# Moving a layer normalization from VectorE to ScalarE in the blend stage of a graph network kernel

## What was changed

The two VectorE operations that wrote `(v - mean) * rstd` into `b_x1` are gone. GpSimd forms `b_off = -mean * rstd` after the reciprocal root, and ScalarE writes `v * rstd + b_off` into the same two parts of `b_x1`, between its exponential and its copies out of PSUM. The semaphore of the reciprocal root now counts two per block. VectorE waits for ScalarE's reads before it writes a slot of `b_v` or of the statistics again.

```diff
--- before.py
+++ after.py
@@ -252,6 +252,7 @@
         b_r = cut_b(2 * D).rearrange("p (s d) -> p s d", s=2)
         stat = sb("stat", [P, TURN, 6])
         mv = sb("mv", [P, TURN, 4])
+        b_off = sb("b_off", [P, TURN])
 
 
         wt = cut(TURN * PAIR * WR, True).rearrange("p (s k d) -> p s k d", s=TURN, k=PAIR)
@@ -556,6 +557,10 @@
                 if there(b):
                     wait(pool, s_bmv, 3 * (b + 1))
                     g.tensor_tensor(mv[:, s, 3:4], mv[:, s, 2:3], half[:, 0:1], ALU.pow).then_inc(s_brstd, 1)
+                    wait_apart(pool, s_brstd, 2 * b + 1)
+                    wait_apart(pool, s_bx1, 2 * (b - 3))
+                    g.tensor_scalar(b_off[:, s:s + 1], mv[:, s, 0:1], mv[:, s, 3:4], -1.0, ALU.mult, ALU.mult
+                                    ).then_inc(s_brstd, 1)
 
             steps(pool, NB, 2, 0, step_b)
 
@@ -689,6 +694,14 @@
                 if there(b + 1):
                     wait(act, s_bm, b + 2)
                     a.activation(b_e[:, n, :], b_e[:, n, :], ACT.Exp, scale=-1.0).then_inc(s_be, 1)
+                if there(b - 1):
+                    wait(act, s_brstd, 2 * b)
+                    wait(act, s_bst[m], landed(b - 5, m) if there(b - 5) else 0)
+                    a.activation(b_x1[:, m, 0:MUL], b_v[:, m, 0:MUL], ACT.Identity, scale=mv[:, m, 3:4],
+                                 bias=b_off[:, m:m + 1]).then_inc(s_bx1, 1)
+                    a.activation(b_x1[:, m, MUL:D].rearrange("p (d u) -> p d u", d=3),
+                                 b_v[:, m, MUL:D].rearrange("p (u d) -> p d u", d=3), ACT.Identity,
+                                 scale=mv[:, m, 3:4], bias=b_off[:, m:m + 1]).then_inc(s_bx1, 1)
                 if there(b - 2):
                     maps = PS[:, 3 + s % 2, :].rearrange("p (j m u) -> p j m u", j=2, m=2)
                     wait(act, s_by, b - 1)
@@ -1227,9 +1240,10 @@
 
 
             def step_b(b, s, there):
-                n, m = (s + 1) % TURN, (s - 1) % TURN
+                n = (s + 1) % TURN
                 if there(b + 1):
                     hs4 = b_h[:, n, :].rearrange("p (h c) -> p h c", h=H)
+                    wait(dve, s_bx1, 2 * (b - 2))
                     wait_apart(dve, s_bt, 2 * (b + 2))
                     v.tensor_tensor(hs4, hs4, rden[:, ds(b + 1, 1), :].rearrange("p o (h c) -> p (o h) c", c=1
                                                                                  ).to_broadcast([P, H, C]),
@@ -1246,16 +1260,11 @@
                     wait(dve, s_belu, b + 1)
                     v.scalar_tensor_tensor(b_v[:, s, :], b_v[:, s, :], 0.0, b_e[:, s, :], ALU.max, ALU.add
                                            ).then_inc(s_bs, 1)
-                if there(b - 1):
-                    wait(dve, s_brstd, b)
-                    wait(dve, s_bst[m], landed(b - 5, m) if there(b - 5) else 0)
-                    normalized(b_x1[:, m, 0:MUL], b_v[:, m, 0:MUL], m).then_inc(s_bx1, 1)
                 if there(b):
                     wait(dve, s_bs, b + 1)
+                    wait(dve, s_brstd, 2 * (b - 3))
+                    wait(dve, s_bx1, 2 * (b - 3))
                     v.bn_stats(stat[:, s, :], b_v[:, s, :]).then_inc(s_bmv, 1)
-                if there(b - 1):
-                    normalized(b_x1[:, m, MUL:D].rearrange("p (d u) -> p d u", d=3),
-                               b_v[:, m, MUL:D].rearrange("p (u d) -> p d u", d=3), m).then_inc(s_bx1, 1)
                 if there(b):
                     mean_and_variance(s, b, s_bmv)
                     variance_plus_eps(s, b, s_bmv)
```

## What the kernel has to compute

```python
def _layernorm(x, axis=-1, eps=1e-05):
    m = jnp.mean(x, axis=axis, keepdims=True)
    v = jnp.var(x, axis=axis, keepdims=True)
    return (x - m) / jnp.sqrt(v + eps)

# end of the first layer
out = agg.reshape(N, H * C) + bias
out = out + x @ skip_W
out = jax.nn.elu(out)

# between the layers
x = _layernorm(x + first_layer(x, ...), axis=-1)
x = _layernorm(x + second_layer(x, ...), axis=-1)
# the second layer begins with xs @ w1_s, xs @ wsc_s, and the same for the three vector parts
```

## The kernel as it stood

| | |
|---|---|
| median of 3 runs | 7575.7 us (7555.63 to 7640.68) |
| the profiled execution | 7561.33 us |
| its span | 7559.6 us |
| TensorE (PE) busy | 7040.1 us, 93% of the span |
| VectorE (DVE) busy | 5218.3 us, 69% |
| GpSimd (POOL) busy | 4758.7 us, 63% |
| ScalarE (ACT) busy | 3727.3 us, 49% |

### One profiled run, no edit

How to read it: one execution, slowest core, us unless ns; L and a number is a source line. 1 busy time by engine, 2 the same in 40 slices (tenths; PEclk the granted TensorE clock), 3 DMA queues, 4 the chain that set the end, 5 groups by cost and what they waited for, 6 DMA issues and landing times.

```text
span 7559.6 us, 216885 instructions
## 1 busy us (share of the span) xinstructions
PE 7040.1 (93%) x46518; PEld 4956.5 (66%) x46519; DVE 5218.3 (69%) x17200; ACT 3727.3 (49%) x11167; POOL 4758.7 (63%) x4057
## 2 busy tenths in 40 slices
PE   6898989899999998888999999999999999999976
PEld 5555555555555555555777777777777777777764
DVE  3667666666666667798666666666666666666678
ACT  2444444444444444444555555555555555555532
POOL 3555555555555555454777777777777777777778
PEclk8889999989988889988999999999999999999999
DMA  5667777767766667644888888888888888888888
GB/s 179 175 183 198 198 197 198 197 188 194 196 184 186 186 186 194 182 154 139 134 134 135 133 134 134 134 134 134 134 135 133 134 134 134 134 134 134 135 229 299
DMA packets 1213482, 1244.72 MB, mean 165 GB/s; under 512 B 216576, under 2 KB 1124737, under 8 KB 1213345
## 3 DMA queue, kind: packets, MB, share of 16 engines
q0 software_dynamic: 328176, 468.28, 40.9%
q1 hardware_dynamic: 885266, 776.00, 33.4%
HBM read 641.49 MB, written 602.17 MB: 165 GB/s over the span
## 4 chain that ended last, share of the span: by engine, by line
PE 73%; issue 11%; SPq 6%; POOL 3%; DVE 3%; DMA 1%; another core or an unknown queue 1%; ACT 1%; DVEq 0%; POOLq 0%; ACTq 0%
PE PS L920 22%; PE PS L938 11%; PE PS L843 10%; PE PS L953 7%; PE PS L835 6%; PE PS L964 5%; PE PS L864 2%; SPq L396 2%; PE PS L968 2%; PE PS L860 2%; DVE big L1152 1%; PE PS L787 1%; PE PS L876 1%; SPq L403 1%
## 5 line engine op out<-in xcount | busy, mean ns | idle before, releaser
L573 POOL DMA_INDIRECT part<-arena,c_idx x1664 | 2600.1, 1563 | 1126.8 <-ACT arena L732 807.9
L534 POOL DMA_INDIRECT big<-h_tab,big x1664 | 1661.5, 998 | 1271.0 <-PE PS L843 859.8
L920 PEld LDWEIGHTS PS<-arena 128*128 128x128 f32 x13312 | 1616.3, 192 | 509.3 <-issue 497.7
L920 PE MATMUL PS<-arena 128*128 128x128 f32 x13312 | 1845.1, 282 | 1.9 <-DVE arena L1321 1.8
L718 ACT COPY arena<-PS 128x512 f32<-128x512 f32 x1664 | 973.7, 585 | 1224.5 <-PE PS L920 900.5
L1152 DVE TENSOR_TENSOR big<-big,PS 128x260 f32 x1664 | 701.3, 421 | 905.1 <-PE PS L843 817.1
L843 PE MATMUL PS<-big 128*128 128x260 f32 x3328 | 1089.3, 439 | 201.3 <-DVE big L1152 150.0
L1282 DVE TENSOR_TENSOR arena<-PS,srcF 128x256 f32<-128x256 f32 x832 | 353.1, 424 | 1150.2 <-PE PS L968 549.7
L843 PEld LDWEIGHTS PS<-big 128*128 128x128 f32 x3328 | 576.6, 201 | 667.3 <-issue 574.8
L835 PE MATMUL PS<-arena 64*128 64x256 f32 x3328 | 1004.7, 425 | 5.7 <-issue 5.3
L938 PE MATMUL PS<-arena,w2m 128*64 128x128 f32 (+1 forms) x6656 | 903.3, 392 | 0.5 <-ACT arena L718 0.4
(11 more groups left out here) (179 smaller groups left out, 9937.8 us busy)
## 6 DMA issues: line engine op xcount, KB each, us to landing
w_tab<-big SPq DMA_DIRECT2D x416, 520.0 KB
arena<-w_tab SPq DMA_DIRECT2D x1664, 130.0 KB
part<-arena SPq DMA_DIRECT2D x1664, 32.1 KB
ot_tab<-big SPq DMA_DIRECT2D x416, 128.0 KB
arena<-ot_tab SPq DMA_DIRECT2D x416, 128.0 KB
arena<-part SPq DMA_DIRECT2D x392, 128.5 KB, 3.5
big<-h_tab,big POOLq DMA_INDIRECT x1664
part<-arena,c_idx POOLq DMA_INDIRECT x1664
```

The source lines that it names most:

```text
L534: pool.indirect_dma_start(hg[:, s, k, :], None, h_tab, bass.IndirectOffsetOnAxis(ap=sidx[:, s, k:k + 1], axis=0)).then_inc(s_hg[s], 16)
L573: pool.indirect_dma_start(part[q], bass.IndirectOffsetOnAxis(ap=c_idx[:, s, k:k + 1], axis=0), o_cmb[:, s, k, :], None, compute_op=ALU.add ...
L920: last = mm(PS[:, T_BANK[k], j * P:(j + 1) * P], mid[:, m % 2, k, 2 * j:2 * j + 2, :].rearrange("p c u -> p (c u)"), same[:, m, k, :], sta ...
```

## Measured

About level: a run takes 0.42% more time than it did.

The kernel after takes 7619.16 us (median of 38 runs), the kernel before in the same comparison 7584.03 us (38 runs). The ratio is 1.0042, with a 95% interval of 1.0025 to 1.0059: the change costs about 32 us (0.42% of 7584).

What follows compares the result with a forecast made beforehand. The prediction took a closing loop through ScalarE and VectorE as the bound: 0.89, 0.70, 0.80 and 1.56 us make 3.95 us a step instead of 4.17, about 22 us gained over 98 steps: 7552 us, range 7500 to 7605 us.

Steps and rivals of the forecast that it cites:

- VectorE's removed work: Blend stage: two L1226 operations leave VectorE, 0.81 us a step; over 98 steps 79 us, the most that could be gained.
- the loop through ScalarE: Blend stage: from VectorE's L1244 through ScalarE and back, it had slack and now closes, so not all 79 us come.
- The sum of that loop: Blend stage, one step: four parts add up to 3.95 us instead of 4.17, about 22 us gained over 98 steps.
- the forecast's first part: Blend stage: from the end of VectorE's L1244 to the end of ScalarE's exponential, 0.89 us.
- the new pair: The two new ScalarE operations after the exponential: bounded by 0.42 us each, estimated at 0.70 us for both.
- first copy, to VectorE's subtraction: ScalarE's two copies and the hand-over, from L695 to the start of VectorE's L1269: 0.80 us.
- VectorE's stretch from the subtraction to the next sum: VectorE from the start of L1269 to the end of the next L1244: 1.56 us.
- GpSimd has room for one more operation: Blend stage: GpSimd's 289 operations average 0.73 us; 210.31 us plus 71 us stays below 417.
- one way to a loss: Blend stage: late GpSimd offset, strided-read ScalarE operations over 0.5 us each; loop about 4.5 us, kernel near 7610 us.
- the next floor: Blend stage: TensorE, busy 338.10 us or 3.45 us a step, stops a shorter loop from reaching VectorE's 3.36 us.

## Afterwards

### Why the prediction was wrong

The prediction forecast a gain of about 22 us, 7552 us in all, and the kernel lost about 32 us. **The cause of the loss: the two new ScalarE operations stand between ScalarE's exponential and its two copies, so they lie in a loop in which ScalarE and VectorE wait for each other, and they hold 0.87 us of every step there.** With nothing changed but their place, behind the copies, the step fell from 4.53 to 3.81 us (4.16 before the change), and the kernel took 0.9955 of the time before instead of 1.0042.

- The prediction said that VectorE's removed work, 0.81 us a step, is only a ceiling, and that the loop through ScalarE closes and takes part of it away. As a mechanism that was right, though VectorE's own work was only 3.90 us of a step (381.94 us over 98), and the subtraction already waited 0.15 us for ScalarE's second copy. With VectorE's two operations put back as unread work beside ScalarE's, 1.22 us a step, the step stayed at 4.51 us: after the change, VectorE's amount of work does not set the pace (in part because the added work took over VectorE's slow moments beside GpSimd, told below).
- The sum of that loop was the step that failed: 3.95 us forecast, 4.54 us measured. The measured figures are means over the steps in which TensorE's granted clock was 1.00 throughout, 31 of the 90 middle steps (before: 65). The parts are worked out from the starts in the timeline; the forecast's first part ran to the end of the exponential, the measured one to the start of the new pair, some 0.1 us earlier:

| part of the loop, us | forecast | before | after |
|---|---|---|---|
| end of the sum, to the new pair | 0.89 | | 0.92 |
| the new pair, to the first copy | 0.70 | | 0.87 |
| first copy, to VectorE's subtraction | 0.80 | | 0.76 |
| subtraction, to the end of the next sum | 1.56 | 1.85 | 1.99 |
| sum | 3.95 | | 4.54 |

- The term most mis-sized was VectorE's stretch from the subtraction to the next sum. The forecast took 1.56 us from a single step of the timeline; the mean over the kernel before was 1.85 us, and would have brought the sum to 4.24 us, no gain against 4.16. After the change it was 1.99 us. In that stretch an operation that takes 0.41 us when GpSimd is idle can take 0.83, and its length goes with which of the two engines started first. The rows show it for the ELU's first operation (L1253) beside GpSimd's two operations of 256 columns (L551, L555), columns start (us), duration (us), engine, line, operation:

```profile
3395.20 0.41 DVE L1253 SCALAR_TENSOR_TENSOR arena<-arena 128x256 f32<-128x256 f32 x1
3395.22 0.97 POOL L555 TENSOR_TENSOR arena<-arena,big 128x256 f32<-128x256 f32 x1 [0.23 <-POOL arena L551]
...
3398.82 0.85 POOL L551 TENSOR_TENSOR arena<-arena 128x256 f32<-128x256 f32 x1
...
3399.11 0.83 DVE L1253 SCALAR_TENSOR_TENSOR arena<-arena 128x256 f32<-128x256 f32 x1
```

- Over the 98 steps of the kernel after, L1253 averaged 0.41 us in the 11 in which its row overlaps none of GpSimd's and 0.64 us in the other 87. Among these it took 0.41 us in all 41 in which L555 began 0.02 to 0.04 us after it (L555 itself then took 0.96 to 0.98 us instead of some 0.72), and 0.61 to 0.95 us in all 44 in which L551 or L555 was already running. In the other 2 GpSimd was at an operation of one column, and it took 0.42. The Trainium skill, page "SBUF — State Buffer", section "SBUF: two separate sides", says that a VectorE operation with two inputs in SBUF and a GpSimd operation that reads SBUF share a port pair; whichever starts first has it for the whole instruction, and the other blocks. The trace agrees (0.41 us where VectorE was first, 0.61 to 0.95 us where it was not); no run here takes GpSimd's overlapping work away.
- The second was the new pair: 0.70 us forecast from a ScalarE operation of 256 columns (0.42 us), 0.87 us measured. The narrow operations are not cheaper than the wide Relu: 425 ns for 64 columns and 627 ns for 192, of which the next operation's start hides a part. With one contiguous operation of 256 columns in place of the pair, it took 585 ns, and the step was 3.92 us. The Trainium skill, page "ScalarE: Activation LUTs", section "What ACT_TABLE_LOAD costs", gives 186 ns plus 0.833 ns a column, and about 93 ns for each per-partition operand; two such operands make 425, 532 and 585 ns (estimates from that page). The trace agrees at 64 and 256 columns to the nanosecond; the 192 columns read with a stride of three took 627 ns, 95 more than the page's figure.
- The pair's 0.87 us did not lengthen the step by 0.87 us, because the loop had slack: before the change VectorE's subtraction began 0.66 us after the end of the second copy, after it 0.14 us (the same steps). The forecast had that right in kind.
- That GpSimd has room for one more operation was right. Without the offset and its wait the step was 4.62 us, not shorter.
- The prediction named one way to a loss: a late offset and over 0.5 us for each ScalarE operation, with a loop of about 4.5 us and 7610 us for the kernel. Its figures came, 4.53 us and 7619 us, but its reason was half right: the strided operation took 0.63 us, the narrow one 0.43, and the offset was not waited for.
- The prediction took TensorE's 3.45 us a step as the next floor. That floor is no fixed amount: the same operations kept TensorE busy for 374 us at a granted clock of 0.79 (after) and for 306 us, 3.13 a step, at 0.96 (the pair behind the copies). No run came down to it.
- TensorE's clock, 0.79 instead of 0.87 in the stage, does not explain the loss: the steps at a granted clock of 1.00 grew from 4.08 to 4.54 us, by 0.46, and all middle steps from 4.18 to 4.57, by 0.39.

### What to carry to other kernels

Work taken from the busiest engine can be worth nothing where it comes back inside a hand-over between that engine and another: draw the loop from one engine's result through the other and back, add it up with means over many steps, and only then compare it with the busy time. Where an in-order engine has to take on new work, its place in the stream decides: behind the results that the partner waits for it gained some 34 us here (22 by the two medians), ahead of them it cost 32 us. Price a small operation with the same operands and stride, not by its column count.

### What the runs showed of the hardware

- On ScalarE, 64 columns with scale and bias read per partition took 425 ns, 192 columns read with a stride of three 627 ns and 256 contiguous columns 585 ns, against 417 ns for 256 columns of Relu with constants.
- A VectorE operation of 256 columns with both inputs in SBUF took 0.41 us when it started ahead of GpSimd's and 0.61 to 0.95 us when it started behind it (41 and 44 steps of the kernel after). So the same operation is short or long by the timing of another engine, and one step of a timeline is a poor sample.
- TensorE's granted clock changed with the order of the other engines' work. In the middle of the stage it fell from 2.4 to 1.2 GHz 9 times in the kernel before, 22 times in the kernel after, and not once with the pair behind the copies, with the same TensorE operations in all three; its means over the stage were 0.87, 0.79 and 0.96. The time that TensorE was not busy hardly differed, 79, 78 and 81 us of the stage, most of it short waits for ScalarE and VectorE in each step. So that idle time alone does not tell what decides; it was not tried.
- 1.22 us a step of added VectorE work did not lengthen the step (4.51 against 4.53 us), partly because operations outside the loop took over the slow moments beside GpSimd.
